# Two-way adjacency matrix kept in device memory for a row gather, and the chunks of its product reordered, in a graph attention kernel

**Trace summary.** The page is one execution under the profiler, slowest core; times in us unless marked ns, Lnnn a source line. Parts: engine busy times, 40 slices in busy tenths (PEclk is TensorE's granted clock), DMA queues, the critical chain, the costliest instruction groups (busy, mean ns, idle before and its releaser), DMA issues.

```text
span 214.9 us, 3043 instructions
## 1 busy us (share of the span) xinstructions
PE 186.0 (87%) x887; PEld 85.4 (40%) x887; DVE 141.7 (66%) x359; ACT 86.0 (40%) x133; POOL 91.9 (43%) x100
## 2 busy tenths in 40 slices
PE   0007999997999999999598999899999999999980
PEld 0002444442444444444554444344444444444430
DVE  7788865899989789488716266674355333895342
ACT  6026665859849832722100420313122121364223
POOL 5777777787777777777863700001000000000000
PEclk9999999999999999999959999999999999999997
DMA  3999999997009998430000850001860000143112
GB/s 117 390 326 372 363 329 335 397 395 239 8 1 247 330 301 303 142 112 0 0 3 18 238 203 0 5 0 57 278 236 0 0 3 0 39 157 146 49 49 77
DMA packets 15757, 33.65 MB, mean 157 GB/s; under 512 B 3896, under 2 KB 4022, under 8 KB 15742
## 3 DMA queue, kind: packets, MB, share of 16 engines
q1 hardware_dynamic: 12526, 30.73, 41.8%
q0 software_dynamic: 3216, 2.74, 4.8%
HBM read 24.87 MB, written 8.60 MB: 156 GB/s over the span
## 4 chain that ended last, share of the span: by engine, by line
PE 66%; DMA 13%; SPq 8%; DVE 6%; ACT 3%; issue 2%; DVEq 0%; POOLq 0%
PE ps L742 22%; PE ps L706 13%; PE ps L718 11%; PE ps L774 10%; DMA stage<-in_adj_t 7%; SPq L440 6%; DMA stage<-in_adj 4%; PE ps L831 3%; DVE work L1188 2%; PE ps L791 2%; PE ps L946 2%; DMA xs<-in_x,first_i 2%; ACT bm L606 1%; SPq L435 1%; ACT xs L695 1%
## 5 line engine op out<-in xcount | busy, mean ns | idle before, releaser
L501 POOL DMA_INDIRECT kept<-in_adj_t,at_idx x79 | 81.9, 1036 | 25.3 <-issue 23.8
L742 PE MATMUL ps<-terms,at 128*128 (+1 forms) x242 | 54.7, 388 | 3.5 <-DVE terms L1048 2.4
L742 PEld LDWEIGHTS ps<-terms,at 128*128 (+1 forms) x242 | 23.8, 100 | 34.3 <-issue 2.7
L774 PE MATMUL ps<-terms,bm 128*128 128x512 f16 x132 | 32.1, 399 | 0.0
L742 PE MATMUL ps<-terms,bm 128*128 (+1 forms) x110 | 23.9, 379 | 0.0
L706 PE MATMUL ps<-stage,at 128*128 128x512 f16 x96 | 22.0, 379 | 0.0
L774 PEld LDWEIGHTS ps<-terms,bm 128*128 128x128 f16 x132 | 13.2, 102 | 15.9 <-issue 3.0
L718 PE MATMUL ps<-stage,at 128*128 128x512 f16 x80 | 18.1, 379 | 0.0
L1553 DVE TENSOR_TENSOR u<-u,ps 128x512 f32<-128x512 f32 x11 | 7.5, 687 | 14.6 <-PE ps L946 14.6
L646 ACT ACTIVATE u<-ps 128x512 f32<-128x512 f32 x10 | 5.5, 601 | 27.6 <-PE ps L774 23.5
L742 PEld LDWEIGHTS ps<-terms,bm 128*128 (+1 forms) x110 | 10.8, 98 | 13.0
(11 more groups left out here) (226 smaller groups left out, 246.5 us busy)
## 6 DMA issues: line engine op xcount, KB each, us to landing
work<-in_adj SPq DMA_DIRECT2D x6, 677.0 KB, 14.2
bm<-in_adj_t SPq DMA_DIRECT2D x5, 677.0 KB, 17.0
u<-in_adj_t SPq DMA_DIRECT2D x4, 677.0 KB, 11.1
stage<-in_adj SPq DMA_DIRECT2D x4, 677.0 KB, 8.9
u_rows<-u SPq DMA_DIRECT2D x10, 257.5 KB
x_rows<-xs SPq DMA_DIRECT2D x10, 256.0 KB
xs<-x_rows SPq DMA_DIRECT2D x10, 256.0 KB
out<-xs SPq DMA_DIRECT2D x10, 256.0 KB
```

The lines of the kernel that those rows point to most:

```text
L501: pool.indirect_dma_start(out=kept[:, c:c + 1], out_offset=None, in_=adj_flat, in_offset=bass.IndirectOffsetOnAxis(ap=at_idx[:, c:c + 1], ...
L742: m = pe.matmul(ps[:, bank_of(i), :], matrix[:, bass.ds(k, 1), i * P:(i + 1) * P].rearrange("p o n -> p (o n)"), terms[:, s, bass.ds(k, 1) ...
L774: m = pe.matmul(ps[:, bx_bank(i), :], bm[:, k, i * P:(i + 1) * P], terms[:, s, k, :], start=(k == 0 and s == 0), stop=(k == C - 1 and s == 1))
```

**Old kernel.**

- median of three runs: 218.58 us
- the profiled execution's own time: 216.88 us
- its span: 214.9 us
- TensorE busy: 186.0 us (87%)
- VectorE busy: 141.7 us (66%)
- ScalarE busy: 86.0 us (40%)
- GpSimd busy: 91.9 us (43%)
- slice with the lowest granted TensorE clock: 0.5 of full speed, about 107 to 113 us
- mean transfer rate: 157 GB/s

**Reference program.**

```python
q = (x[sub] @ Wq.T + bq).reshape(-1, 8, 64)
k = (x[obj] @ Wk.T + bk).reshape(-1, 8, 64)
scores[:, sub, obj] = ((q * k).sum(-1) / 8).T      # zero elsewhere
scores = where(adj == 0, -inf, scores); diagonal = 1e-07
x1 = layernorm(x + (softmax(scores, 2).sum(0) / 8) @ x)
A = (adj + adj.T) * 0.5 + eye;  d = rowsum(A) ** -0.5
y = adj @ (d[:, None] * A * d[None, :]) @ x1
out = layernorm(x1 + y)
```

**Modification.** The two-way matrix is written to device memory as fp16 rows when it is ready, ahead of the stores of u and x1; each slot's row is then gathered whole into bm_e, in place of a gathered row of adj and one of its transpose (fp32), an index comparison and two additions on VectorE. On TensorE, chunks 6, 7 and most of 8 move ahead of the last packs, chunk 9 is spread over the steps for the slots, and six of chunk 10's eleven steps move ahead of dz; chunk 10 uses bank 0 in place of 5. The scores' maximum is taken in two instructions, one for each bank; q times k comes before the preparations of the correction; a loop for further slot tiles moves ahead of the sums.

```diff
+TWO_WAY = [(0, 6), (6, C - 1), (C - 1, C)]
+        bm_rows = nc.dram_tensor("bm_rows", [N, NP], f16).ap()
         def bx_bank(i):
-            return i % 5 if i < C - 1 else 5
+            return i % 5
             # SyncE, after the loads of wq_t and wk_t, before the stores of u
+            for m, (lo, hi) in enumerate(TWO_WAY):
+                sp.wait_ge(bm_ready, m + 1)
+                for i in range(lo, hi):
+                    for a, b in node_rows(i):
+                        sp.dma_start(bm_rows[i * P + a:i * P + b, :], bm[a:b, i, :]).then_inc(bm_stored, 16)
             # GpSimd
-            pool.iota(node_row, pattern=[[1, NP]], base=0, channel_multiplier=0, **imp).then_inc(nodes_ready, 1)
             def gather_rows(index):
-                gather(pair_rows[:, 0, :], adj, index[:, 0:1], l4_adj)
-                gather(pair_rows[:, 1, :], adj_t, index[:, 0:1], l4_adj_t)
                 gather(own_u, u_rows, index[:, 0:1], l4_own)
                 gather(row_x0, x1_rows[0:N, :], index[:, 0:1], l4_x0)
             pool_wait(l1_slots, tiles * 2)
+            gather(bm_e, bm_rows, first_i[:, 0:1], l4_bm)
             # ScalarE
             act.wait_ge(u_stored, STORED)
-            for i in range(7):
+            for i in range(6):
                 bx_evacuate(i)
             act.activation(warm[:, :], eps_c[:, :], ACT.Exp).then_inc(warmed, 1)
+            for i in range(6, 9):
+                bx_evacuate(i)
...
-            bx_evacuate(7)
+            bx_evacuate(9)
             row_root(0)
-            bx_evacuate(8)
-            bx_evacuate(9)
             # TensorE
             for b in range(EARLY):
                 ranks_of(b)
+            last = len(KEPT) - 1
             bx_chunk(5)
+            bx_chunk(6, 0, 5)
+            pack(0)
+            pack(1)
+            bx_chunk(6, 5, 8)
+            pack(2)
+            pack(3)
             ranks_of(EARLY)
-            for b in range(EARLY):
-                pack(b)
-            bx_chunk(6, 0, 4)
-            last = len(KEPT) - 1
+            bx_chunk(6, 8, C)
+            bx_chunk(7, 0, 4)
+            pack(EARLY)
+            bx_chunk(7, 4, C)
+            bx_chunk(8, 0, 5)
             ranks_of(last)
...
-            bx_chunk(6, 4, 7)
-            pack(EARLY)
+            bx_chunk(8, 5, 8)
             pack(last)
+            bx_chunk(8, 8, C)
...
             id_rows(slots[:, 0, SUB1:SUB1 + 1], slots[:, 0, KEY:KEY + 1])
-            bx_chunk(6, 7, C)
             bias_of(1)
+            bx_chunk(9, 0, 2)
             pe.wait_ge(once_ready, 1)
             pe.matmul(ps[:, 5, NS:NS + 1], once0[:, :], ones[:, 0:1], start=True, stop=True).then_inc(n_done, 1)
-            pe.wait_ge(t_obj, 16)
-            turn_rows(1, x_obj)
+            bx_chunk(9, 2, 3)
             pe.wait_ge(id_read, 2)
             pe.wait_ge(n_read, 1)
             bias_of(0)
+            pe.wait_ge(t_obj, 16)
+            turn_rows(1, x_obj)
+            bx_chunk(9, 3, 4)
...
             away_rows()
-            bx_chunk(7, 0, 4)
+            bx_chunk(9, 4, 6)
             score_rows(lambda h: scores[:, 0, h:h + 1])      # now signals each bank
-            bx_chunk(7, 4, 9)
+            bx_chunk(9, 6, 9)
...
-            bx_chunk(7, 9, C)
-            bx_chunk(8, 0, 1)
+            bx_chunk(9, 9, C)
...
             pe.matmul(ps[:, 6, :], share0[:, :], x_obj, start=True, stop=True).then_inc(l4_sum, 1)
+            bx_chunk(C - 1, 0, 6)
...
-            bx_chunk(8, 1, C)
-            bx_chunk(9)
...
             pe.wait_ge(l4_dz, tiles)
+            pe.wait_ge(l4_bm, tiles * 16)
             change_product(0, last_done, last_added, 0)
             change_product(1, last_done, last_added, 0)
-            bx_chunk(C - 1)
+            bx_chunk(C - 1, 6, C)
             # VectorE
-            def pair_sums(step, t, rows):
-                step(dve.tensor_scalar(bm_e, node_row, rows[:, SUB:SUB + 1], 2.0, ALU.is_equal, ALU.mult))
-                for w, landed_in in ((0, l4_adj), (1, l4_adj_t)):
-                    dve.wait_ge(landed_in, 16 * t + 16)
-                    step(dve.tensor_tensor(bm_e[:, 0:N], bm_e[:, 0:N], pair_rows[:, w, :], ALU.add))
...
-            pair_sums(main, 0, mine)
+            products(main, 0, scores[:, 0, 0:HEADS], l1_tile)
             dve.wait_ge(l4_own, 16)
...
-            products(main, 0, scores[:, 0, 0:HEADS], l1_tile)
...
-                dve.wait_ge(s_row, turn + 1)
-                step(dve.tensor_reduce(into, ps[:, 6:8, :].rearrange("p b (h s) -> p (b h) s", s=P), AX.X, ALU.max))
+                dve.wait_ge(s_row, turn * 2 + 1)
+                dve.tensor_reduce(into[:, 0:4], ps[:, 6, :].rearrange("p (h s) -> p h s", s=P), AX.X, ALU.max).then_inc(step.sem, 1)
+                step.n += 1
+                dve.wait_ge(s_row, turn * 2 + 2)
+                step(dve.tensor_reduce(into[:, 4:8], ps[:, 7, :].rearrange("p (h s) -> p h s", s=P), AX.X, ALU.max))
...
+            with later(dve, tiles, v_passed) as o:            # moved up
+                dve.wait_ge(l3_sum, 1)
+                sums_turn(o, o)
+                ...
             dve.wait_ge(l2_exp, 1)
             before_sums(first, v_step)
...
             dve.wait_ge(l3_sum, 1)
-            with later(dve, tiles, v_passed) as o:
-                ...
             inverse_sums(main)
```

More of the change, by code:

```diff
@@ L66, in __call__ @@
         self.eng.wait_ge(self.sem, self.base + self.n)
-PACK_STEPS, SCORE_STEPS, ROW_STEPS, LOOP2_STEPS, SUM_STEPS, LOOP3_STEPS = 4, 3, 8, 7, 4, 14
-LOOP4_STEPS, TOTAL_STEPS = 20, 2
+PACK_STEPS, SCORE_STEPS, ROW_STEPS, LOOP2_STEPS, SUM_STEPS, LOOP3_STEPS = 4, 3, 9, 7, 4, 14
+LOOP4_STEPS, TOTAL_STEPS = 17, 2
 def build(nc, x, adj, adj_t, pairs, wq_t, bq, wk_t, bk, out):
@@ L160, in home @@
             return spare[:, homes_of[0] - n:homes_of[0]]
-        pair_rows = home(2 * N).rearrange("p (w n) -> p w n", w=2)
-        node_row = home(NP // 2).bitcast(f16)
         own_u = home(HU)
@@ L292, in build @@
         u_stored = sem("u_stored")
-        nodes_ready = sem("nodes_ready")
+        bm_stored = sem("bm_stored")
         x1_stored = sem("x1_stored")
@@ L330, in build @@
         left0 = sem("left0")
-        pre0 = sem("pre0")
         l3_step = sem("l3_step")
@@ L356, in build @@
         l4_x0 = sem("l4_x0")
-        l4_adj = sem("l4_adj")
-        l4_adj_t = sem("l4_adj_t")
+        l4_bm = sem("l4_bm")
         l4_dz = sem("l4_dz")
@@ L528, in _ @@
             pool_wait(u_stored, STORED)
+            pool_wait(bm_stored, STORED)
             pool_wait(first_idx, 1)
@@ L568, in _ @@
                 gather_rows(row_i)
+                gather(bm_e, bm_rows, row_i[:, 0:1], l4_bm)
                 gather(x_own, x, row_i[:, 0:1], l4_sub)
@@ L768, in bx_chunk @@
             def bx_chunk(i, lo=0, hi=C):
-                if lo == 0 and i < C - 1:
+                if lo == 0:
                     pe.wait_ge(bx_out, i - 4)
@@ L870, in score_rows @@
                                   is_transpose=True, start=False, stop=h % 4 == 3)
-                m.then_inc(s_row, 1)
+                    if h % 4 == 3:
+                        m.then_inc(s_row, 1)
             with later(pe, tiles) as t:
@@ L950, in _ @@
                 pe.wait_ge(l4_dz, t)
+                pe.wait_ge(l4_bm, 16 * t)
                 for c in range(C):
@@ L958, in _ @@
             pe.wait_ge(l4_dz, tiles)
+            pe.wait_ge(l4_bm, tiles * 16)
             change_product(0, last_done, last_added, 0)
             change_product(1, last_done, last_added, 0)
-            bx_chunk(C - 1)
+            bx_chunk(C - 1, 6, C)
             def bank_taken(i):
-                if i == 5:
+                if i == 0:
                     pe.wait_ge(last_chunk, 1)
-                else:
-                    pe.wait_ge(bx_out, i + 6 if i else 6)
+                elif i < 5:
+                    pe.wait_ge(bx_out, i + 6)
             for k in range(C):
@@ L973, in _ @@
                 together_step(k, k == 0, k == C - 1, bank_taken, lambda k: pe.wait_ge(zt_lo, k + 1), at, y_done,
-                              [1, 2, 3, 4, 0, 5] if k == 0 else GROUP_A)
+                              [1, 2, 3, 4, 5, 0] if k == 0 else GROUP_A)
             pe.wait_ge(last_added, C)
@@ L1150, in _ @@
             dve.wait_ge(at_odd, 5)
-            for lo, hi in ((0, 6), (6, C - 1), (C - 1, C)):
+            for lo, hi in TWO_WAY:
                 own_entries(lo, hi)
             two_way(0, 7)
-            add_identity(0, 6)
+            add_identity(*TWO_WAY[0])
             dense_rows(0)
@@ L1157, in _ @@
             two_way(7, C)
-            add_identity(6, C - 1)
-            add_identity(C - 1, C)
+            add_identity(*TWO_WAY[1])
+            add_identity(*TWO_WAY[2])
             low_terms(0, 6)
@@ L1293, in _, with products @@
             dve.wait_ge(n_read, 1)
-            dve.wait_ge(nodes_ready, 1)
-            pair_sums(main, 0, mine)
+            def products(step, t, into, done):
+                dve.wait_ge(l1_q, t + 1)
```

(16 more changed lines are left out.)

**After the run.** The edit cost 1.9% of the run time.

The kernel with the change takes 222.11 us, median of ten runs, against 218.57 us before; the ratio is 1.0189, with a 95% interval of 1.0137 to 1.0241. It is slower. The profiled execution took 221.22 us, with a span of 219.3 us, 4.4 us more than before.

A forecast was written before the change was run, and what follows sets the result against it. From 97 to 146.81 us, TensorE and the chain from the last gathered entries to dz alternate as the limit. dz 1.4 us later, less 2.6 us behind it, gives about -1.2 us: 217.4 us, range 214.8 to 220.2.

The forecast's parts named there:

- what the store costs: Transfers ahead of chunk 5: the stored matrix adds 3.8 MB and may hold chunk 5 up to 1 us.
- a dz taken up 1.4 us later: Before the difference products: dz ready near 148.2 us, 1.4 us after TensorE took it up before, at 146.81.
- The time of the last pack itself: TensorE, behind 82 matmuls and 72 packs from 97.17 us: the pack ends near 119.5 instead of 115.1 us.
- The chain from the slots to dz: From the last pack to dz, 29.7 us before: loses about 1 us and gains about 2.
- The loss: In the chain to dz: about 1 us, object-row transposes standing behind chunk 8's six steps, the count and its bias.
- The gains: In the chain to dz: about 2 us from dropped additions to bm_e, an earlier maximum and the moved loop.
- The maximum by bank: In the chain to dz: the maximum starts a bank earlier, part of the gain of about 2 us.
- The moved loop: Before the sums: the loop takes most of an idle 0.97 us, part of the gain of about 2 us.
- The tail: Behind dz: only ten of chunk 10's 22 matmuls are left, 2.6 us less.
- the strongest way to a slower kernel: TensorE idles about 4 us before dz; if its clock falls, some 2.5 us are lost in the final product: 220.0 us.
- TensorE's idle and slow time before the change: TensorE: the idle 2.68 us before rank group 4 and about 1.8 us lost to a low clock could be won.

**Why the prediction was wrong.**

Forecast were 217.4 us, a little faster than before; measured were 222.11 us, 1.9% slower.

- **The main cause.** The packed slots, which everything up to the correction dz waits for, are read 8.2 us later than before (123.36 instead of 115.17 us), and dz follows 8.7 us later. Two things make that up. The store of the two-way matrix, queued ahead of the stores of u, delays the evacuation of product two's first chunks and with it chunk 5 by 3.0 us; with the store put last alone the slots were read 3.2 us earlier and the kernel was 0.7% slower than the one before (0.1 to 1.2%), no longer 1.9%. The other 5.0 us are the order on TensorE: 82 matmuls of chunks 5 to 8 stand ahead of the last pack, where 36 stood before. With 24 of them put behind it, and the store last, the slots were read at 116.21 us and the kernel took 215.44 us, 1.5% less than before, with the rest of the change in place but for one step of chunk 10. With TensorE's order as before and the store still early, the kernel was level with the one before (1.0016). By the time of the slots the order is the larger part, 5.0 of 8.2 us; by the kernel times with one part undone, 1.0016 and 1.0067, their intervals overlap.
- **The step that failed first: what the store costs.** The forecast's sum was a dz taken up 1.4 us later and a tail 2.6 us shorter. The store was named beside it, at up to 1 us, without a working, and stood in the sum at nothing; it cost 3.2 us at the slots. The time of the last pack itself was nearly right: forecast near 119.5 us, and without the stall the slots were read at 120.14. So of the 5.4 us by which dz came later than forecast (153.56 instead of 148.2 us), 3.2 are the stall, 1.5 the chain that the next point tells of, and 0.6 the pack. The last stores of u are issued at 90 to 92 us instead of 87 to 88, behind all of the matrix's 3.8 MB, and land near 99; ScalarE waits 8.1 us for them. With the store last, u had landed before 94.9 us; the transfers at 96 to 100 us were full (share 1.00) and nothing waited. The Trainium skill, in "DMA: Bandwidth & Descriptors", section "Queues, rings and completion order", says that each transfer engine consumes a queue's descriptors in ring order. The trace agrees in the outcome, but it does not show the rings: 3.9 us of the delay are there already when SyncE issues the last store of u (92.2 instead of 88.3 us).
- **The chain from the slots to dz.** It was to lose 1 us and gain 2; it took 30.2 us instead of 29.7. The loss came as forecast: the projections end 14.6 us after the slots are read, 13.5 before, because the object rows are transposed behind chunk 8's last steps, the count and its bias. The gains had been put too high: with the store last and TensorE's order as before the chain took 29.0 us, so together they are worth 0.7. One came: the scores are ready 1.5 us after the projections instead of 2.1. Before, the additions to bm_e ended at 128.60 us, the projections at 128.70, and three preparations of the correction kept VectorE until 129.4; now q times k comes ahead of these and the additions are gone (no run separates the two). The maximum by bank gained nothing, because VectorE and not TensorE set its start: the first four transposes of the scores end at 140.14 us, but VectorE works on the preparations until 140.09, and the maximum starts 0.58 us after that. These 0.58 us are the same in every run with the change's order on VectorE, also where the maximum starts before the eighth transpose has ended (131.31 against 131.60 us with both parts put back). In the chain of work that ended last, steps of VectorE's own sequencer fill them. From the scores to the maximum it takes 2.5 us (before 2.4). The moved loop gained nothing either: from the exponentials to the sum of both parts it is 1.72 us (before 1.75); the wait of 1.28 us now stands ahead of the three small operations instead of 0.97 us behind them.
- **The tail.** Ten instead of 22 matmuls of chunk 10 behind dz were to save 2.6 us; 2.54 were saved. That was right.
- **The clock.** The forecast named as the strongest way to a slower kernel a fall of the clock in the idle time before dz. It did fall, but in the twelve matmuls ahead of dz (3.98 us instead of 2.6, granted 0.50 from 146 to 149 us), where TensorE had 2.88 us to spare, and cost nothing. The time ended on that side for another reason. With 24 matmuls put behind the last pack and the store last the clock fell behind dz: twelve matmuls took 4.44 us, so some 1.8 us were lost there in the profiled execution.
- **How the terms combine.** TensorE's idle and slow time before the change, the gain that was sought, was recovered: no wait before rank group 4, full clock in the packs. But the work put there was taken from the waits behind the pack, and TensorE then idles 3.0 us at chunk 5 and 6.4 us between pack and dz, of it 2.88 before dz. In the kernel before, TensorE was the limit and dz had 1.94 us to spare; now the chain to dz is the limit, and each microsecond by which the last pack is late, beyond that spare time, is a microsecond of the end: with the store put last alone, slots, dz and the end of the span each came 3.2 us earlier.

**What to carry to other kernels.**

Before work is moved into an idle stretch of an in-order engine, compare when the engine reaches the first instruction of the dependent chain with when that instruction's input is there: filler up to the input's arrival is nearly free, every matmul beyond it delays the chain, and the waits behind, from which it was taken, then stand empty. A store that nobody needs soon belongs behind the stores whose landing frees a buffer; here the place in the queue counted, not the total traffic. Overlap that is planned by an earlier signal (a maximum on the first of two banks) is worth only as much as the engine that waits for it is free earlier, here nothing.

**What the runs showed of the hardware.**

- A pack matmul of three columns takes about 64 ns at either clock: 64 in 4.09 us before the change, with 20 matmuls in the microsecond from 105 us (granted clock 1.00) and 19 in that from 107 us (0.50), and 32 in 2.08 us after it, at 1.00.
- Before the change and with both parts put back, TensorE was idle for 2.7 us, the 64 packs followed in one run, and in them the granted clock fell to 0.50, until 112 to 113 us. With TensorE's order as before and the store early no idle stood right ahead of the packs, and the clock was still 0.50 at 110 to 112 us. With the change, the packs in two halves, six full matmuls between and dense work ahead, it stayed at 1.00 from 104 to 120 us.
- An idle 1.98 us before the difference products was followed by a clock of 0.50 at 148 to 150 us (24 matmuls put behind the last pack, store last), while after the change the idle 2.88 us at the same place, soon after a stretch at 0.50, was followed by 1.00. How long the wait is does not by itself tell whether the clock falls.
